# A decoder layer on one core: the shared expert's weights staged in four buffers and converted in attention steps 0 to 3

## The chip, the cores and the metric

The kernel runs on one core of one Trainium2 chip. Its time is the device time of one execution in microseconds (us), lower is better. The core has five engines that run side by side, each with its own list of instructions in a fixed order: PE (matmuls; PEld is its weight load), DVE (vector), ACT (scalar, activations), POOL (GpSimd) and SP, which here only issues DMA transfers. They wait for each other through semaphores.

## The reference, cut to what matters

A pre-layernorm decoder layer on x of 16 x 256 rows of width 256: linear attention, cross attention to 77 context rows, and a mixture of experts with one shared expert.

```
x = x + attn(layernorm(x), W)                       # elu+1 features, KV state per sequence
x = x + xattn(layernorm(x), ctx, ctx, Wq, ..., bv)  # softmax over 77 context rows
x = x + ffn(layernorm(x), ...)
ffn(x) = gelu(x @ Wfc_s + bfc_s) @ Wproj_s + bproj_s           # the shared expert, all rows
       + sum over top-2 of 8 experts of gate * (gelu(x @ Wfc[e] + bfc[e]) @ Wproj[e] + bproj[e])
```

Wfc_s is 256 x 1024 and Wproj_s is 1024 x 256, both float32.

## The kernel before

Each matmul of a float32 value is made from float16 parts. A weight or an activation is scaled and split into a high part (rounded to float16) and a low part (what the rounding left), and three matmuls (high by high, high by low, low by high) take the place of one. So every weight has to be loaded as float32 into a staging buffer, copied by ACT to the high part, and passed once more by DVE, which subtracts the high part from the scaled weight to get the low part.

All weights in their float16 parts live in two large tiles, `w1` and `w2` (named w_parts in the profile). Each has 18 halves of 2048 float16 columns: halves 0 to 15 for the eight experts, halves 16 and 17 for the shared expert. Before an expert's half is filled, its space serves as working memory of the attention phase (`lend`, lines 168 to 176, gives out parts of w1's halves 4 to 7 and 12 to 15 and of w2's halves 4 to 7; a list of attention tiles follows there, all named w_parts in the profile). `words(w, first, n)` is the float32 view of such halves. The two true staging buffers are `stage1` and `stage2` (stage_w in the profile, 4 KB per partition each; `flat_stage`, line 218). They hold the attention's projection matrix first.

The attention phase runs in steps. One step i works at once on several sequences (there are 16, numbered 0 to 15) in a software pipeline: keys, values and queries of sequence i, the attention output of i - 1, the context's keys of i - 2, the scores and softmax of i - 3, the third normalisation of i - 4 and the routing logits of i - 5. Steps run from -2 to 17 (`LAST` is 15) and are written out for each engine in a function `step(i)`; the order in it is the order of the engine's instructions. On PE a step's landmarks are L1480 (state of the linear attention), L1499 (its output, which waits for ACT's copy of the state, L681), L1447 (a turn of the softmax's result, which waits for ACT's exponentials, L711), L1520 (keys and values, twelve matmuls of 512 columns) and L1457 (the weighted values). On DVE the step ends with L1108 (query features) and the next begins with statistics (L965) and the maximum of the scores (L973), on which ACT's exponentials wait. DVE's L994, after PE's L1457, adds the cross attention to the rows.

Steps 0 and 1 hold extra one-time work. ACT in step 0, after the last two activations on the queries (L809, L812), copies the transposed biases and two transposed weights out of PSUM (three times L681) and converts the router's weights (L828); in step 1 it converts the folded attention weight (L831). PE's fold (L1373, L1379) stands in step 1.

The shared expert's four pieces (first and second half of Wfc_s, called (1, 0) and (1, 1); first and second half of Wproj_s, (2, 0) and (2, 1)), 512 KB each, go through the two staging buffers. SP loads the first half of both in step 1 (L452, L454) once the projection matrix is out of the buffers, the second half of Wfc_s in step 6 (L490) and of Wproj_s in step 8 (L493), each after the buffer's earlier piece is split. The table `SPLIT_STEPS` (line 363) says in which step ACT converts which piece: `convert_shared` (L687), one activation of 1024 columns, stands after L812. DVE's `split_shared` (L914) does the low part in two chunks of 512 columns, one at the end of the next step and one at the end of the step after that, so that steps 4 to 11 bear one chunk each:

```
SPLIT_STEPS = {3: (1, 0), 5: (2, 0), 7: (1, 1), 9: (2, 1)}
...
if i - 1 in SPLIT_STEPS:
    split_shared(*SPLIT_STEPS[i - 1], 0)
elif i - 2 in SPLIT_STEPS:
    split_shared(*SPLIT_STEPS[i - 2], 1)
```

The shared expert is first used in step 16, where PE waits for both low parts to be complete. After the attention phase the experts' weights pass through the same staging buffers while the shared expert's blocks run, and then the routed blocks run.

All of SP's transfers go through one hardware queue on 16 DMA engines: rows of x, transposes of the normalised rows (L460, L474), context rows (L499), the rows' stores, the weights, and fills of the buffer of routed rows (L513).

Of the kernel before, what the change touches and what calls it, by code (L numbers as in the profile page):

```python
# [30 lines left out]
ds = bass.ds  # L31
# [15 lines left out]
def decoder_layer(nc, x, ctx_in, attn_w, wq_in, bq_in, wk_in, bk_in, wv_in, bv_in,  # L47
# [3 lines left out]
    E, _, H = fc.shape  # L51
# [6 lines left out]
    NSH = T // BLK  # L58
# [39 lines left out]
    with ExitStack() as stack:  # L98
# [64 lines left out]
        def words(w, first, halves):  # L163

            return w[:, first * 2048:(first + halves) * 2048].bitcast(F32)
# [51 lines left out]

        flat_stage = [stage1[:, :], stage2[:, :, :].rearrange("p c n -> p (c n)")]
        lent_stage = [words(w1, 2 * E - 2 + c, 1) for c in range(2)]

        def stage_of(half):

# [87 lines left out]


        s = {}
        for name in ("proj_loaded0 proj_loaded1 proj_hi proj_lo const_loaded x_loaded ctx_loaded w1_loaded w2_loaded w1_lent w2_lent "
                     "x2_stored pads_stored ones_set ident_set pow_set biasT_done bias_ready sixteen_set wr_hi wr_ready "
                     "sums_step stats_step var_ready rstd_ready xn1_ready xn2_ready xn3_ready "
                     "hi1_ready hi2_ready hi3_ready lo1_ready lo2_ready lo3_ready turned1 turned2 turned3_0 turned3_1 "
                     "shift_ready kv_done q_done expk_ready v_copied expq_ready reluk_ready reluq_ready kfeat_ready qfeat_ready "
                     "state_done state_copied attn_done z_step x1_ready "
                     "wkT_done wqT_done wkT_copied wqT_copied fold_done cols_done fold_hi wv_hi cols_hi fold_ready "
                     "ctxT_done ctxT_hi ctxT_lo k2v2_done key_hi key_ready v2_ready "  # L320
                     "scores_done smax_step smax_ready p_ready rinv_ready pT_done pT_copied pv_done x2_ready "
                     "logits_done top_step below_set w1_hi w2_hi w1_lo w2_lo "
                     "route_step route_iota exp_gate counts_done picked_ready routed rows_sent "
                     "up_done gelu_done g_hi g_hi_act g_ready down_done y_read y_ready "
                     "meta_taken carried meta_loaded xT_loaded0 xT_loaded1 xh_loaded0 xh_loaded1 xh_loaded2 xh_loaded3 x2blk_loaded b2_loaded0 b2_loaded1 "
                     "y_stored0 y_stored1 y_added y_part").split():
            s[name] = sem(name)
# [32 lines left out]
            for i in range(end, B + LAG + 1):  # L360
                step(i)

        SPLIT_STEPS = {3: (1, 0), 5: (2, 0), 7: (1, 1), 9: (2, 1)}

        def stream(eng, body):

# [29 lines left out]
        def in_lent(half):  # L396

            return half < NSH - 2 and half % 2 == 1

        def stage_loads(half):  # L400

            lent = (half + 1) // 2
            return lent if in_lent(half) else 2 + half + 1 - min(lent, NSH // 2 - 1)

        def fetches(G):

# [15 lines left out]
        def _(sp):  # L422
# [19 lines left out]

            def load_half(half, before):

                shared = isinstance(half, int) and half >= 2 * E
                a = w1_shared[half - 2 * E] if shared else w1_half[ds(half, 1)].rearrange("a p f -> p (a f)")
                c = w2_shared[half - 2 * E] if shared else w2_half[ds(half, 1)].rearrange("a p c n -> p (a c) n")
                at, name = flat_stage, "loaded"
                if not shared and in_lent(half):
                    at, name = lent_stage, "lent"  # L450
                sp.wait_ge(s["w1_lo"], before)
                sp.dma_start(at[0], a).then_inc(s["w1_" + name], 16)  # L452
                sp.wait_ge(s["w2_lo"], before)
                sp.dma_start(at[1].rearrange("p (c n) -> p c n", c=4), c).then_inc(s["w2_" + name], 16)  # L454
# [27 lines left out]
                sp.dma_start(tiles_of(x2_dram, b), rows[:, ds(b * TB, TB), 0:D]).then_inc(s["x2_stored"], 16)  # L482

            def step(i):
                if i == 1:
                    sp.wait_ge(s["proj_lo"], 1)
                    load_half(2 * E, 0)
                elif i == 6:
                    sp.wait_ge(s["w1_lo"], 1)
                    sp.dma_start(stage1[:, :], w1_shared[1]).then_inc(s["w1_loaded"], 16)  # L490
                elif i == 8:
                    sp.wait_ge(s["w2_lo"], 1)
                    sp.dma_start(stage2[:, :, :], w2_shared[1]).then_inc(s["w2_loaded"], 16)  # L493
                if i > 0:
                    load_x(i + 3)
                if live(i - 1):
                    b = i - 1
                    sp.wait_ge(s["ctxT_done"], b)
                    sp.dma_start(ctx_sb[0:CK, :], ctx_in[ds(b, 1)].rearrange("b s d -> s (b d)"))\  # L499
                        .then_inc(s["ctx_loaded"], 16)  # L500
                if live(i - 2):
                    turn_norm(1, i - 2)
                if live(i - 3):
                    store_x2(i - 3)
                if live(i + 1):
                    turn_norm(0, i + 1)
                if live(i - 4):
                    turn_third(i - 4)
                if i <= 0:
                    load_x(i + 3)  # L510
                if 1 <= i <= PAD_STEPS:
                    n = i - 1
                    sp.dma_start(rows_dram.rearrange("(n q p) w -> n p q w", p=P, q=PADS * TB)[ds(n, 1)]  # L513
                                 .rearrange("n p q w -> p (n q) w"),
                                 pad_row.rearrange("p (q w) -> p q w", q=1).broadcast_to([P, PADS * TB, ROW]))\
                        .then_inc(s["pads_stored"], 16)
# [162 lines left out]
        def _(act):  # L679
# [2 lines left out]

            def convert_shared(which, half):

                w, stage, name = ((w1, flat_stage[0], "w1"), (w2, flat_stage[1], "w2"))[which - 1]
                act.wait_ge(s[name + "_loaded"], (half + 1) * 16)
                act.activation(w[:, ds((2 * E + half) * 2048, 1024)], stage, ACT.Copy, scale=W_SCALE)\  # L687
                    .then_inc(s[name + "_hi"], 1)

# [71 lines left out]
            def step(i):  # L761
# [54 lines left out]
                elif i == LAST + 2:  # L816
                    gelu(5, E)
                    exp_table()
                if i in SPLIT_STEPS:
                    convert_shared(*SPLIT_STEPS[i])  # L820
                if i == 0:
                    act.wait_ge(s["biasT_done"], 1)
                    copy(bias_cols[:, :], biasT_ps, "bias_ready")
# [57 lines left out]
        def _(dve):  # L881
# [26 lines left out]

            def split_shared(which, half, chunk):

                w, stage, name = ((w1, flat_stage[0], "w1"), (w2, flat_stage[1], "w2"))[which - 1]
                first = (2 * E + half) * 2048 + chunk * 512
                dve.wait_ge(s[name + "_hi"], half + 1)
                op = dve.scalar_tensor_tensor(w[:, ds(first + 1024, 512)], stage[:, chunk * 512:chunk * 512 + 512], W_SCALE,  # L914
# [106 lines left out]
            def step(i):  # L1021
# [84 lines left out]
                if live(i):  # L1106
                    got(dve, "reluq_ready", i)
                    dve.scalar_tensor_tensor(qfeatT, expq, 1.0, qfeatT, ALU.min, ALU.add).then_inc(s["qfeat_ready"], 1)  # L1108
                if i - 1 in SPLIT_STEPS:
                    split_shared(*SPLIT_STEPS[i - 1], 0)  # L1110
                elif i - 2 in SPLIT_STEPS:
                    split_shared(*SPLIT_STEPS[i - 2], 1)
                if i == 1:
                    dve.wait_ge(s["fold_hi"], 1)
                    dve.scalar_tensor_tensor(fold16[:, :, 1, :], fold_ps, A_SCALE, fold16[:, :, 0, :],
# [543 lines left out]
```

## Time and profile before

| what | us |
|---|---|
| median of the runs shown | 764.33 |
| the lowest of them | 763.49 |
| the profiled execution, its own time | 764.01 |
| its span, first to last instruction | 762.2 |
| PE busy in the span | 733.3 (96%) |
| DVE busy | 590.8 (78%) |
| ACT busy | 413.0 (54%) |
| POOL busy | 229.6 (30%) |

The attention phase takes the first 190 us or so of the span. Starts and durations in the profile count from the span's first instruction. Busy shares of PE are modelled ends, so a busy PE need not be at its peak. Where a view says `[0.69 <-ACT w_parts L681]`, the engine stood idle for 0.69 us before this instruction, and what ended the wait is named.

### The profile page before, as it was taken

To read this page: it belongs to the slowest core of one execution; us is meant where nothing else is said; L and a number is where in the kernel's file an instruction comes from. 1 tells how busy PE (TensorE), PEld (TensorE's weight loads), DVE (VectorE), ACT (ScalarE), POOL (GpSimd) and SP (SyncE) were. 2 spreads that over 40 slices of the span, in tenths; PEclk is the share of its full clock that TensorE was granted. 3 is DMA by queue.
4 is the path that set the end of the run, shared out by engine and by line. 5 is a ranking of instruction groups with operands and counts; after the bars stand their busy time and mean duration, and the time that the engine had idled before them with its cause. 6 is when DMAs were issued, how large, how long until landed. Compare 5 with 4: busy or idle time off the path is not lost.

```text
span 762.2 us, 21931 instructions
## 1 busy us (share of the span) xinstructions
PE 733.3 (96%) x6887; PEld 615.8 (81%) x6887; DVE 590.8 (78%) x1800; ACT 413.0 (54%) x937; POOL 229.6 (30%) x221
## 2 busy tenths in 40 slices
PE   3999999999889999999999999999999999999995
PEld 1777677787678888888888888888888888888783
DVE  4589999998878988998776766677666767777774
ACT  3567767666777667667533333333333334555552
POOL 2110110111012076666113323333223333333333
PEclk9999999999999999999999999999999999999999
DMA  5667898965372479998634444444344434344431
GB/s 147 176 160 176 217 216 205 201 163 106 75 187 71 126 241 304 297 300 265 188 52 64 66 71 70 65 59 65 66 72 65 58 66 71 70 75 71 70 69 22
DMA packets 163123, 97.29 MB, mean 128 GB/s; under 512 B 105260, under 2 KB 158408, under 8 KB 163016
## 3 DMA queue, kind: packets, MB, share of 16 engines
q1 hardware_dynamic: 149720, 78.81, 42.1%
q0 software_dynamic: 13296, 17.09, 12.8%
q8 instruction: 63, 1.03, 0.6%
q14 instruction: 44, 0.36, 0.2%
HBM read 38.73 MB, written 36.15 MB: 98 GB/s over the span
## 4 chain that ended last, share of the span: by engine, by line
PE 89%; DVE 4%; DMA 2%; SPq 1%; issue 1%; ACT 1%; POOL 0%; POOLq 0%; DVEq 0%; ACTq 0%
PE bank_kv L1422 9%; PE bank_kv L1423 9%; PE bank_kv L1424 9%; PE bank L1399 6%; PE bank L1401 6%; PE bank L1400 6%; PE bank_st L1401 6%; PE bank_st L1399 6%; PE bank_st L1400 6%; PE bank_kv L1520 5%; PE bank_kv L1415 5%; PE bank_st L1499 4%; PE bank_st L1480 3%; PE bank L1550 2%; PE bank_kv L1416 2%; PE bank L1457 1%
## 5 line engine op out<-in xcount | busy, mean ns | idle before, releaser
L748 ACT ACTIVATE expert_buffers<-bank_st,bias_columns 128x256 f32<-128x256 f32 (+1 forms) x248 | 108.2, 437 | 134.2 <-DVE expert_buffers L1018 73.9
L1422 PE MATMUL bank_kv<-w_parts,expert_buffers 128*128 (+1 forms) x656 | 179.2, 273 | 1.4 <-DVE expert_buffers L1018 1.4
L1424 PE MATMUL bank_kv<-w_parts,expert_buffers 128*128 (+1 forms) x656 | 179.1, 273 | 0.0
L1423 PE MATMUL bank_kv<-w_parts,expert_buffers 128*128 (+1 forms) x656 | 179.1, 273 | 0.0
L748 ACT ACTIVATE expert_buffers<-bank,bias_columns 128x256 f32<-128x256 f32 (+1 forms) x246 | 107.3, 437 | 130.5 <-PE bank L1401 100.4
L1018 DVE SCALAR_TENSOR_TENSOR expert_buffers<-expert_buffers 128x256 f16<-128x256 f32 x328 | 138.8, 424 | 22.0 <-ACT expert_buffers L754 12.4
L1017 DVE TENSOR_SCALAR expert_buffers<-expert_buffers 128x256 f16<-128x256 f32 x260 | 82.2, 316 | 63.2 <-ACT expert_buffers L748 56.3
L669 POOL DMA_INDIRECT out<-expert_buffers,token x71 | 118.2, 1664 | 17.1 <-issue 16.8
L1401 PE MATMUL bank_st<-expert_buffers,w_parts 128*128 128x256 f16 (+1 forms) x368 | 87.1, 248 | 0.0
L1399 PE MATMUL bank<-expert_buffers,w_parts 128*128 128x256 f16 (+1 forms) x368 | 86.9, 248 | 0.2 <-issue 0.2
L1401 PE MATMUL bank<-expert_buffers,w_parts 128*128 128x256 f16 (+1 forms) x368 | 87.0, 248 | 0.0
L1400 PE MATMUL bank<-expert_buffers,w_parts 128*128 128x256 f16 (+1 forms) x368 | 86.9, 248 | 0.0
L1400 PE MATMUL bank_st<-expert_buffers,w_parts 128*128 128x256 f16 (+1 forms) x368 | 86.9, 248 | 0.0
L1399 PE MATMUL bank_st<-expert_buffers,w_parts 128*128 128x256 f16 (+1 forms) x368 | 86.9, 248 | 0.0
L623 POOL TENSOR_TENSOR rstd<-var_eps,minus_half 128x6 f32<-128x6 f32 x21 | 28.8, 1372 | 188.9 <-DVE var_eps L1005 188.9
L666 POOL TENSOR_TENSOR wait_carrier<-minus_half 128x1 f32<-128x1 f32 x46 | 9.1, 197 | 247.8 <-DVE expert_buffers L1282 183.5
L650 POOL DMA_INDIRECT rows_by_expert<-rows,dest_rows x64 | 65.7, 1027 | 51.4 <-ACT expert_buffers L748 23.5
L1422 PEld LDWEIGHTS bank_kv<-w_parts,expert_buffers 128*128 128x128 f16 x656 | 64.3, 98 | 10.3 <-DVE expert_buffers L1018 2.6
L1423 PEld LDWEIGHTS bank_kv<-w_parts,expert_buffers 128*128 128x128 f16 x656 | 64.3, 98 | 7.5
L1424 PEld LDWEIGHTS bank_kv<-w_parts,expert_buffers 128*128 128x128 f16 x656 | 64.3, 98 | 7.5
L1415 PE MATMUL bank_kv<-w_parts,expert_buffers 128*128 x168 | 63.2, 378 | 0.5 <-DVE expert_buffers L1314 0.5
L1520 PE MATMUL bank_kv<-w_parts 128*128 128x512 f16 x192 | 46.6, 395 | 12.0 <-DMA w_parts<-w_parts 12.0
(224 smaller groups left out, 1564.6 us busy)
## 6 DMA issues: line engine op xcount, KB each, us to landing
rows_by_expert<-w_parts SPq DMA_DIRECT2D x12, 795.0 KB, 5.1
stage_w<-in_L_ffn_Wfc SPq DMA_DIRECT2D x9, 512.0 KB, 5.6
stage_w<-in_L_ffn_Wproj SPq DMA_DIRECT2D x9, 512.0 KB, 5.3
rows<-in_x SPq DMA_DIRECT2D x16, 256.0 KB, 4.9
x_residual<-rows SPq DMA_DIRECT2D x16, 256.0 KB, 2.8
expert_buffers<-x_residual SPq DMA_DIRECT2D x16, 256.0 KB, 3.0
out<-expert_buffers SPq DMA_DIRECT2D x16, 256.0 KB, 4.4
w_parts<-in_L_ffn_Wfc SPq DMA_DIRECT2D x7, 512.0 KB, 5.2
```

What stands on the lines that cost most here:

```text
L669: pool.indirect_dma_start(out=out_rows, out_offset=bass.IndirectOffsetOnAxis(ap=token[slot][:, t:t + 1].bitcast(U32), axis=0), in_=ybuf[sl ...
L748: act.activation(spare[:, at], hid_of(c)[:, 0:width(G)], ACT.Gelu_apprx_tanh, bias=bias, scale=UNSCALE).then_inc(s["gelu_done"], 1)
L1017: chain(dve.tensor_scalar(g[:, 0, :], spare, A_SCALE, None, ALU.mult), "g_hi", c + 1 - act_splits(c))
L1018: dve.scalar_tensor_tensor(g[:, 1, :], spare, A_SCALE, g[:, 0, :], ALU.mult, ALU.subtract)\
L1399: pe.matmul(out_f, w_hi, x_hi, start=k == 0, stop=False)
L1400: pe.matmul(out_f, w_hi, x_lo, start=False, stop=False)
L1401: op = pe.matmul(out_f, w_lo, x_hi, start=False, stop=k == DK - 1)
L1415: pe.matmul(y, g[:, 0, :], both, start=f == 0, stop=False, skip_group_check=True)
L1422: pe.matmul(y, g[:, 0, tile(t)], w_hi, start=f == 0 and t == 0, stop=False, skip_group_check=True)
L1423: pe.matmul(y, g[:, 0, tile(t)], w_lo, start=False, stop=False, skip_group_check=True)
L1424: op = pe.matmul(y, g[:, 1, tile(t)], w_hi, start=False, stop=f == FC - 1, skip_group_check=True)
L1520: op = pe.matmul(bank_kv[:, t, :], xnT[0][:, t, a, k, :], proj16[:, k, c, D:3 * D], start=(k, a, c) == (0, 0, 0), stop=(k, a, c) == (DK - ...
```

## The change

The staging of the shared expert moves into four buffers of its own, which are the spaces of halves 0 and 1 in w1 and in w2 (not lent to anyone in the attention phase). SP issues all four loads in step 0, after the load of sequence 3's rows and before everything of step 1, with no wait before them; each has a semaphore of its own. ACT converts (1, 0) in step 0, (2, 0) and (1, 1) in step 1 and (2, 1) in step 2, each time after L812. DVE makes both chunks of each piece in the step after: two chunks at the end of step 1, four at the end of step 2, two at the end of step 3. The loads of steps 1, 6 and 8 go away.

```
+        shared_stage = [[words(w, half, 1) for half in range(2)] for w in (w1, w2)]
...
-        SPLIT_STEPS = {3: (1, 0), 5: (2, 0), 7: (1, 1), 9: (2, 1)}
+        SPLIT_STEPS = {0: ((1, 0),), 1: ((2, 0), (1, 1)), 2: ((2, 1),)}
...
             def step(i):
-                if i == 1:
-                    sp.wait_ge(s["proj_lo"], 1)
-                    load_half(2 * E, 0)
-                elif i == 6:
-                    sp.wait_ge(s["w1_lo"], 1)
-                    sp.dma_start(stage1[:, :], w1_shared[1]).then_inc(s["w1_loaded"], 16)
-                elif i == 8:
-                    sp.wait_ge(s["w2_lo"], 1)
-                    sp.dma_start(stage2[:, :, :], w2_shared[1]).then_inc(s["w2_loaded"], 16)
...
                 if i <= 0:
                     load_x(i + 3)
+                if i == 0:
+                    for half in range(2):
+                        sp.dma_start(shared_stage[0][half], w1_shared[half]).then_inc(s[f"w1_shared{half}"], 16)
+                        sp.dma_start(shared_stage[1][half].rearrange("p (c n) -> p c n", c=4), w2_shared[half])\
+                            .then_inc(s[f"w2_shared{half}"], 16)
...
             def convert_shared(which, half):
-                w, stage, name = ((w1, flat_stage[0], "w1"), (w2, flat_stage[1], "w2"))[which - 1]
-                act.wait_ge(s[name + "_loaded"], (half + 1) * 16)
+                w, stage, name = ((w1, shared_stage[0][half], "w1"), (w2, shared_stage[1][half], "w2"))[which - 1]
+                act.wait_ge(s[f"{name}_shared{half}"], 16)
...
-                if i in SPLIT_STEPS:
-                    convert_shared(*SPLIT_STEPS[i])
+                for which, half in SPLIT_STEPS.get(i, ()):
+                    convert_shared(which, half)
...
-                if i - 1 in SPLIT_STEPS:
-                    split_shared(*SPLIT_STEPS[i - 1], 0)
-                elif i - 2 in SPLIT_STEPS:
-                    split_shared(*SPLIT_STEPS[i - 2], 1)
+                for which, half in SPLIT_STEPS.get(i - 1, ()):
+                    for chunk in range(2):
+                        split_shared(which, half, chunk)
```

(The rest of the diff follows from this: four semaphores are added, `split_shared` reads the new buffers, and the count of earlier loads in `stage_loads` loses its 2.)

The order of the instructions on ACT, end of step 0 and start of step 1, in the kernel before. L809 and L812 are the query activations, L681 copies the biases, two transposed weights and (waiting for state_done) the attention state:

```order
L809 ACTIVATE w_parts<-bank 128x512 [waits q_done]
L812 ACTIVATE w_parts<-bank 128x512
L681 ACTIVATE bias_columns<-bank 128x76 [waits biasT_done]
L681 ACTIVATE w_parts<-bank 128x512 [waits wkT_done]
L681 ACTIVATE w_parts<-bank 128x512 [waits wqT_done]
L828 ACTIVATE w_parts<-w_parts 128x2x8
L681 ACTIVATE w_parts<-bank_st 128x514 [waits state_done]
```

The same place in the changed kernel, where line numbers are four lower (L677 is the copy, L683 the conversion):

```order
L805 ACTIVATE w_parts<-bank 128x512 [waits q_done]
L808 ACTIVATE w_parts<-bank 128x512
L683 ACTIVATE w_parts<-w_parts 128x1024 [waits w1_shared0]
L677 ACTIVATE bias_columns<-bank 128x76 [waits biasT_done]
L677 ACTIVATE w_parts<-bank 128x512 [waits wkT_done]
L677 ACTIVATE w_parts<-bank 128x512 [waits wqT_done]
L824 ACTIVATE w_parts<-w_parts 128x2x8
L677 ACTIVATE w_parts<-bank_st 128x514 [waits state_done]
```

One conversion with a wait for a transfer now stands ahead of the copies, the state's among them.

The order on SP from the transpose for sequence 1 to the transpose for sequence 2, in the changed kernel. L467 are loads of x, L504 and L505 the shared weights, L490 the context rows:

```order
L460 DMA_TRANSPOSE w_parts<-w_parts 128x8x128 [waits q_done,lo1_ready]
L467 DMA rows<-in_x 128x2x256 [waits x_loaded]
L504 DMA w_parts<-in_L_ffn_Wfc_s 128x1024
L505 DMA w_parts<-in_L_ffn_Wproj_s 128x4x256
L504 DMA w_parts<-in_L_ffn_Wfc_s 128x1024
L505 DMA w_parts<-in_L_ffn_Wproj_s 128x4x256
L467 DMA rows<-in_x 128x2x256 [waits x_loaded]
L490 DMA w_parts<-in_ctx 77x256 [waits ctxT_done]
```

The first load of Wfc_s keeps its place in the queue (before, L452 and L454 stood there); the two loads behind it are new there.

## Rows read from the trace of the kernel before

**Rows 1.** The page, part 4: the chain that ended last, shares by engine.

```profile
PE 89%; DVE 4%; DMA 2%; SPq 1%; issue 1%; ACT 1%; POOL 0%; POOLq 0%; DVEq 0%; ACTq 0%
```

**Rows 2.** Windows: stretch, us, busy of PE, PEld, DVE, ACT, POOL, PEclk, DMA share, GB/s.

```profile
100.00:120.00 20.00, 19.92 (x172) 14.47 (x171) 19.51 (x64) 14.47 (x39) 1.43 (x2) 1.00 1.01 229
160.00:180.00 20.00, 20.00 (x187) 15.28 (x186) 18.20 (x61) 14.39 (x35) 2.65 (x2) 1.00 0.59 142
```

**Rows 3.** Timeline of DVE: start, us, engine, line, operation, tiles, [idle before <-releaser].

```profile
168.73 0.32 DVE L973 TENSOR_REDUCE nmax<-bank 128x2 f32<-128x154 f32 x1 [0.29 <-PE bank L1439]
```

**Rows 4.** The chain in order of time, L1520 of six steps, one L914: start, us, what.

```profile
12.01 5.28 PE bank_kv L1520 x12
...
46.77 2.59 PE bank_kv L1520 x12
...
57.62 2.59 PE bank_kv L1520 x12
...
66.07 0.60 DVE w_parts L914
...
69.01 2.59 PE bank_kv L1520 x12
...
159.99 2.59 PE bank_kv L1520 x12
...
171.03 2.59 PE bank_kv L1520 x12
```

**Rows 5.** Timeline of ACT, end of step 0, and the conversion in step 3.

```profile
19.49 0.59 ACT L812 ACTIVATE w_parts<-bank 128x512 f32<-128x512 f32 x1
19.96 0.24 ACT L681 ACTIVATE bias_columns<-bank 128x76 f32<-128x76 f32 x1
...
21.68 0.60 ACT L681 ACTIVATE w_parts<-bank_st 128x514 f32<-128x514 f32 x1 [0.40 <-PE bank_st L1480]
...
53.76 1.06 ACT L687 ACTIVATE w_parts<-stage_w 128x1024 f16<-128x1024 f32 x1
54.71 0.60 ACT L681 ACTIVATE w_parts<-bank_st 128x514 f32<-128x514 f32 x1
```

**Rows 6.** Timeline of PE, the attention output of step 1.

```profile
22.33 2.00 PE L1499 MATMUL bank_st<-w_parts 128*128 128x257 f32 x8 [0.69 <-ACT w_parts L681]
```

**Rows 7.** Timeline of SP, issue of the first shared load.

```profile
21.74 0.42 SPq L452 DMA_DIRECT2D stage_w<-in_L_ffn_Wfc_s  x1
```

**Rows 8.** DMA issues from 21.0 to 24.0: tile, engine, count, KB, us from issue to landing.

```profile
stage_w<-in_L_ffn_Wfc_s SPq DMA_DIRECT2D x1, 512.0 KB, 4.4
stage_w<-in_L_ffn_Wproj_s SPq DMA_DIRECT2D x1, 512.0 KB, 5.5
```

**Rows 9.** Windows of 1 us, columns as in rows 2: before and after PE's stops.

```profile
202.00:203.00 1.00, 0.74 (x4) 0.61 (x5) 1.00 (x4) 0.72 (x3) 0.00 (x0) 0.60 0.03 8
...
205.00:206.00 1.00, 1.00 (x6) 0.87 (x5) 0.00 (x0) 0.99 (x2) 0.00 (x0) 0.69 1.02 197
...
753.00:754.00 1.00, 0.81 (x4) 0.32 (x4) 0.37 (x2) 0.00 (x0) 1.00 (x1) 1.00 0.00 0
...
758.00:759.00 1.00, 0.00 (x0) 0.00 (x0) 0.00 (x0) 0.00 (x0) 0.00 (x0) 0.79 0.07 1
```

**Rows 10.** Timeline of ACT, the last piece of the exponentials in steps 3 and 4.

```profile
45.60 0.20 ACT L711 ACTIVATION_READ_ACCUMULATOR w_parts<-bank,nbias 128x1 f32 x1
...
56.85 0.20 ACT L711 ACTIVATION_READ_ACCUMULATOR w_parts<-bank,nbias 128x1 f32 x1
```

**Rows 11.** The chain in order of time, L1447 of steps 3, 4 and 5.

```profile
46.55 0.22 PE bank L1447 x2
...
57.40 0.22 PE bank L1447 x2
...
68.57 0.44 PE bank L1447 x2
```

**Rows 12.** Timeline of DVE, the cross attention's sum in step 3.

```profile
50.33 0.88 DVE L994 SCALAR_TENSOR_TENSOR rows<-bank,rinv,rows 128x256 f32<-128x256 f32 x2 [0.93 <-PE bank L1457]
```

More of the change, by code:

```diff
@@ L312, in decoder_layer @@
         s = {}
-        for name in ("proj_loaded0 proj_loaded1 proj_hi proj_lo const_loaded x_loaded ctx_loaded w1_loaded w2_loaded w1_lent w2_lent "
+        for name in ("proj_loaded0 proj_loaded1 proj_hi proj_lo const_loaded x_loaded ctx_loaded w1_loaded w2_loaded w1_lent w2_lent w1_shared0 w1_shared1 w2_shared0 w2_shared1 "
                      "x2_stored pads_stored ones_set ident_set pow_set biasT_done bias_ready sixteen_set wr_hi wr_ready "
@@ L402, in stage_loads @@
             lent = (half + 1) // 2
-            return lent if in_lent(half) else 2 + half + 1 - min(lent, NSH // 2 - 1)
+            return lent if in_lent(half) else half + 1 - min(lent, NSH // 2 - 1)
         def fetches(G):
@@ L443, in load_half @@
             def load_half(half, before):
-                shared = isinstance(half, int) and half >= 2 * E
-                a = w1_shared[half - 2 * E] if shared else w1_half[ds(half, 1)].rearrange("a p f -> p (a f)")
-                c = w2_shared[half - 2 * E] if shared else w2_half[ds(half, 1)].rearrange("a p c n -> p (a c) n")
+                a = w1_half[ds(half, 1)].rearrange("a p f -> p (a f)")
+                c = w2_half[ds(half, 1)].rearrange("a p c n -> p (a c) n")
                 at, name = flat_stage, "loaded"
-                if not shared and in_lent(half):
+                if in_lent(half):
                     at, name = lent_stage, "lent"
@@ L909, in split_shared @@
             def split_shared(which, half, chunk):
-                w, stage, name = ((w1, flat_stage[0], "w1"), (w2, flat_stage[1], "w2"))[which - 1]
+                w, stage, name = ((w1, shared_stage[0][half], "w1"), (w2, shared_stage[1][half], "w2"))[which - 1]
                 first = (2 * E + half) * 2048 + chunk * 512
```

## Prediction

> **What bounds the kernel now.** I read the page first: the chain that ended last is PE for 89% and DVE for 4% [rows 1]. That is an average, so the windows by stage came next, because the change touches only the first 190 us. They show two regimes of the attention phase. From 100 to 120 DVE is busy 19.51 of 20 us, from 160 to 180 only 18.20, with PE full in both [rows 2]. The timeline of DVE says the same from the other side: in the late steps its maximum of the scores waits for PE [rows 3], while in steps 5 to 12 the view shows no wait on DVE at all. The chain in order of time then gives the length of a step, from L1520 (keys and values) of one step to that of the next: 57.62 to 69.01 is 11.39 from step 4 to 5; 69.01 to 159.99 is 90.98 for the eight steps from 5 to 13; 159.99 to 171.03 is 11.04 for step 13 to 14, without a chunk of `split_shared` [rows 4]. So steps with a chunk are bound by DVE, and without one PE takes over at 11.04: of the 0.60 that a chunk takes on DVE's chain [rows 4] about 0.35 comes out of the step. Last I read step 0 on ACT, PE, SP and the DMA queue, where the new work goes.
>
> **Part 1: the conversion in step 0 waits for its transfer.** ACT ends L812 and begins the bias copy at 19.96 [rows 5]. In the changed order the conversion of (1, 0) stands between the two and waits for a load that SP issues behind the transpose for sequence 1 and a load of x, where L452 stands now, at 21.74 [rows 7]. That load landed 4.4 after its issue, at 26.14 [rows 8]. So ACT stands from 19.96 to 26.14, 6.18. Then comes the conversion, 1.06 long with the next instruction 0.95 after it [rows 5]. Behind it in ACT's list are the bias copy, two weight copies, the router's weights, and the copy of the attention state, for which PE's L1499 waits: that copy began at 21.68 after 0.40 of idle [rows 5], and L1499 began at 22.33 [rows 6]. PE takes its list in order, so everything of step 1 waits behind L1499; DVE (through L1499 and L1520) and SP's next transpose follow. The shift is 6.18 + 0.95 - 0.40 = 6.7. From below, the transfer cannot have landed before its issue ends at 22.16: 2.7. From above, if the four loads shared the engines to the end: the second load landed at 22.21 + 5.5 = 27.7, 1.6 after the first [rows 8] (22.21 being the issue 0.47 after 21.74), so two more end at 30.9, and the shift is 11.4. I take 6.7, since the two landings read as one transfer after the other.
>
> **Part 2: PE's clock.** PE would stand from its last matmul before 21.7 to L1499 at 29.1, over 7 us. The trace has two stops to compare. At the end PE's last matmuls lie in 753 to 754, and the granted clock is 1.00 until it falls in 758 to 759 (mean 0.79 there, 0.50 after), less than 6 us later; and after short stops around 198 to 202 it stood at 1.2 GHz from within the stretch with mean 0.60 to within that with 0.69, 0.8 + 2 + 0.6 = 3.4 us [rows 9]. So I expect L1499 to begin at 1.2 instead of 2.4 GHz. The price at half speed is half the time spent there: 1.7 for 3.4 us. The nearest row for a start after a long stop is the very first L1520: 5.28 against 2.59 for the same twelve matmuls [rows 4], 2.7 lost (the granted clock is written as 1.00 there, but the duration is that of half speed). From below the cost is zero, if the clock does not fall. I take 2.2, between 1.7 and 2.7. The Trainium skill, "TensorE: Matmul & The Clock Gate", section on HAM oscillation, speaks against this change in the same way: a wait for a DMA long enough lets the clock fall, and the matmuls behind it start cold. By that rule the sum stands as it is here; without it, 2.2 less. The trace agrees with the rule in rows 9.
>
> **Part 3: eight chunks of DVE in steps 1 to 3.** In step 1 two chunks and on ACT two conversions stand before the fold's conversion, about 1.3 us. They lie beside the fold on PE and DVE's wait for L1499 in step 2 and cost nothing; without that cover they would cost 1.3. In step 2 four chunks, 2.4, stand before the maximum of the scores of step 3. ACT's exponentials ended at 45.80, and PE took the result at 46.55 (L1447) [rows 10, 11]: 0.75 of slack. So PE waits 2.40 - 0.75 = 1.65; and L1447 takes 0.44 instead of 0.22 where it had to wait [rows 11]: 1.9. DVE was late by more than PE then, but its L994 waited 0.93 for PE [rows 12], which takes up the rest. In step 3 two chunks, 1.2, against exponentials that end at 57.05 and L1447 at 57.40, 0.35: 0.85 + 0.22 = 1.1. Bounds: 0 below, the full 2.4 + 1.2 above. Together 3.0. The conversion of (2, 1) on ACT in step 2 delays the state's copy by some 0.2, which lies under the wait of L1447.
>
> **Part 4: what is taken away.** Steps 4 to 11 lose their chunk. From step 4 to 5, the PE work is that of step 3 to 4 (routing logits come in only later), so 57.62 - 46.77 = 10.85 instead of 11.39 [rows 4]: -0.5. From 5 to 13, eight steps of 11.04 are 88.32 instead of 90.98: -2.7. Late next is PE itself. From below nothing is gained, if something else holds these steps at 11.39; from above, eight chunks of 0.60 give -4.8. I take -3.2. ACT's four conversions leave steps 3, 5, 7 and 9, where ACT is busy 14.47 of 20 [rows 2]: nothing.
>
> **Part 5: the queues.** SP issues four loads in step 0 instead of two in step 1, about 0.45 each, and none in steps 6 and 8; after them it waits for the rows of sequence 3 in any case. On the DMA engines the rows of sequence 4 and the context of sequence 0 land behind 1 MB more, some 3.2 us later (two loads of 1.6), while their readers in step 2 are late by more through part 1: nothing. If part 1 fell away, this cover would go too, and up to 3 us could show there. From 100 to 120 the DMA engines are full (share 1.01 [rows 2]), and one of the loads that go was there; no wait of PE for a transfer is shown in those steps, so I take nothing.
>
> **The sum.** 6.7 + 2.2 + 1.9 + 1.1 - 0.5 - 2.7 = +8.7. Against the profiled execution's own 764.01 this is 772.7. From step 13 on nothing differs, and what follows is PE's work, so the shift goes to the end. The median of the runs shown is 764.33, 0.3 above: 773.0.
>
> **Rivals.**
> - The clock does not fall: 773.0 - 2.2 = 770.8. For it: the granted clock is written as 1.00 in the first stretch, and the stop is not at the program's end. Against: rows 9.
> - The first load lands with the last: ACT waits till 30.9, +4.7: 777.7. For it: all four are in the queue before the first has landed. Against: the landings of rows 8, one after the other. The Trainium skill, "DMA: Bandwidth & Descriptors", section on queues, rings and completion order, has each engine take its descriptors in ring order, which speaks against this rival; rows 8 agree.
> - Slower by over 2%: the four loads end together and at a slow rate. Some 330 GB/s (512 KB in 1.6 us) underlie the landing at 30.9. At the 142 GB/s that the DMA engines moved from 160 to 180 [rows 2], 2.1 MB take 14.8 from 21.74 and land at 36.5, 10.4 later than 26.14: 783.4. It decides below some 190 GB/s. Against: rows 8 show the faster rate right there.
> - Not slower: ACT's wait is covered, as PE has other work or ACT's list is not what holds L1499. Then parts 1 and 2 go, and +3.0 - 3.2 leaves 764.1; with the chunks of part 3 hidden too, 761.1. For it: ACT is busy only 54% of the span, so it has idle time. Against: L1499 already waits 0.69 for this ACT list [rows 6], and the conversion stands ahead in it.
>
> **How the numbers follow.** Chances: the forecast 0.57, no fall of the clock 0.19, first load with the last 0.13, over 2% slower 0.06, not slower 0.05. The limit of 2%, about what a measurement of this kernel can tell from no change, lies at 749.0 and 779.6. So slower by over 2% is 0.06, faster by over 2% 0.01 (all that is left of the last rival with parts that I do not see), within 2% 0.93. The range: from 768, which holds the rival without the clock's fall with 2.8 less for part 3, to 778.5, which holds the rival of the late landing. Left out are the last two rivals and the rest of their kind, under 2 in 10.
>
> **What would show it.** On ACT, the conversion in step 0 with about 6 us of idle before it, ended by a DMA; PE's L1499 near 29 instead of 22.33, and a granted clock of 0.50 around it; L1447 of step 3 waiting for L711; L1520 starts 11.04 apart from step 5 on, with waits on DVE in steps 5 to 12. The forecast is wrong if the conversion shows no idle, if the steps stay at 11.39, or if L1520 of step 13 does not lie some 9 us later than 159.99.

## The result, and the profile after

The median is 773.16 us for the changed kernel and 763.98 for the kernel before beside it, of four executions each (one of the kernel before is an outlier of 4344.75). The ratio on record is 1.0115, 95% interval [1.0103, 1.0127]; the two medians divided give 1.0120, which lies inside it. The forecast was 773.0, in a range of 768.0 to 778.5. The profiled execution took 772.62 us with a span of 770.9, 8.7 longer than before.

The page's chain that ended last, by engine, changed as follows:

```profile
PE 84%; DVE 6%; DMA 3%; ACT 3%; issue 2%; POOL 0%; SPq 0%; POOLq 0%; DVEq 0%; ACTq 0%
```

PE had 89% [rows 1]; what it lost went to DMA, ACT and DVE. Where that is, the timelines of step 0 say. ACT after the query activations (start, us, engine, line, tiles, idle before and releaser), to be held against [rows 5]:

```profile
19.48 0.59 ACT L808 ACTIVATE w_parts<-bank 128x512 f32<-128x512 f32 x1
25.79 1.06 ACT L683 ACTIVATE w_parts<-w_parts 128x1024 f16<-128x1024 f32 x1 [5.72 <-DMA w_parts<-in_L_ffn_Wfc_s]
26.75 0.22 ACT L677 ACTIVATE bias_columns<-bank 128x76 f32<-128x76 f32 x1
...
27.93 0.61 ACT L677 ACTIVATE w_parts<-bank_st 128x514 f32<-128x514 f32 x1
```

The conversion waits 5.72 us for its load, and the copy of the attention state, which PE's next instruction needs, comes at 27.93 instead of 21.68. On PE (L1494 was L1499, L1515 was L1520; against [rows 6]):

```profile
19.73 1.90 PE L1475 MATMUL bank_st<-w_parts 128*128 128x257 f32 x8
28.59 3.41 PE L1494 MATMUL bank_st<-w_parts 128*128 128x257 f32 x8 [6.96 <-ACT w_parts L677]
31.84 2.75 PE L1515 MATMUL bank_kv<-w_parts 128*128 128x512 f16 x12
```

L1494 starts 6.26 later than before (28.59 against 22.33), and its eight matmuls take 3.41 instead of 2.00. Windows of 1 us give the reason (stretch, us, busy of PE, PEclk, DMA share, GB/s):

```profile
23.00:24.00 1.00, 0.00 (x0) 1.00 1.25 288
24.00:25.00 1.00, 0.00 (x0) 0.83 0.87 336
25.00:26.00 1.00, 0.00 (x0) 0.50 0.92 304
...
30.00:31.00 1.00, 1.00 (x4) 0.50 0.45 138
31.00:32.00 1.00, 1.00 (x5) 0.76 0.00 0
32.00:33.00 1.00, 1.00 (x6) 1.00 0.00 0
```

PE's last matmul of step 0 ended at 21.63, the clock fell to 1.2 GHz between 24 and 25, PE started again at 28.59, and full speed came back between 31 and 32. From L1494's start to L1515's are 3.25 us instead of 1.84: the clock's price in this execution is 1.41.

The four loads, one DMA issue each in the order of SP (KB, us from issue to landing):

```profile
w_parts<-in_L_ffn_Wfc_s SPq DMA_DIRECT2D x1, 512.0 KB, 4.0
w_parts<-in_L_ffn_Wproj_s SPq DMA_DIRECT2D x1, 512.0 KB, 5.5
w_parts<-in_L_ffn_Wfc_s SPq DMA_DIRECT2D x1, 512.0 KB, 6.3
w_parts<-in_L_ffn_Wproj_s SPq DMA_DIRECT2D x1, 512.0 KB, 7.3
```

Issued at 21.72, 22.24, 22.72 and 23.26, they landed at about 25.7, 27.7, 29.0 and 30.6: one after the other, the first hardly touched by the three behind it (4.0 from issue to landing, 4.4 with one behind it in [rows 8]).

The chain in order of time then shows what became of the steps (against [rows 4] and [rows 11]; L1442 was L1447):

```profile
32.00 2.59 PE bank_kv L1515 x12
...
55.93 0.44 PE bank L1442 x2
56.38 2.59 PE bank_kv L1515 x12
...
68.37 2.59 PE bank_kv L1515 x12
...
80.03 2.76 PE bank_kv L1515 x12
...
91.23 2.59 PE bank_kv L1515 x12
...
168.49 2.59 PE bank_kv L1515 x12
...
190.56 2.59 PE bank_kv L1515 x12
```

Three waits on PE's timeline belong to it:

```profile
55.93 0.44 PE L1442 MATMUL bank<-ident,w_parts 128*77 128x128 f32 x2 [1.54 <-ACT w_parts L707]
...
67.93 0.44 PE L1442 MATMUL bank<-ident,w_parts 128*77 128x128 f32 x2 [0.92 <-ACT w_parts L707]
...
80.03 2.76 PE L1515 MATMUL bank_kv<-w_parts 128*128 128x512 f16 x12 [0.80 <-DMA w_parts<-w_parts]
```

The first two are DVE's chunks in steps 2 and 3, seen through ACT: L707, the exponentials, waits for DVE's maximum (L969, L970), which stands behind the chunks (L910). For the first of the two waits:

```profile
51.55 2.49 DVE L910 SCALAR_TENSOR_TENSOR w_parts<-w_parts 128x512 f16<-128x512 f32 x4
...
55.16 0.33 ACT L707 ACTIVATE w_parts<-bank,nbias 128x77 f32<-128x77 f32 x1 [2.82 <-DVE nbias L970]
```

The third was not in the forecast: a transpose, issued by SP at 74.69, landed 5.3 us later, while the one issued at 62.70 for the step before took 3.2. From step 6 to 13 DVE waits for PE in every step, as in this line; in the kernel before L994 has this wait from step 13 on, and none in steps 5 to 12:

```profile
94.79 0.88 DVE L990 SCALAR_TENSOR_TENSOR rows<-bank,rinv,rows 128x256 f32<-128x256 f32 x2 [0.33 <-PE bank L1452]
```

How far the changed kernel is behind, by the start of keys and values (L1515 minus L1520 in the two chains; before, steps 1 and 15 start at 24.33 and 182.06). The row at 80.03 is 0.17 longer than its fellows (2.76 against 2.59), because the chain enters L1515 at its very start there and not through L1442; here and below such a row is taken as starting 0.17 later, so that like stands against like:

| at | forecast, us behind | measured |
|---|---|---|
| step 1 | 8.9 | 7.67 |
| step 3 | 10.8 | 9.61 |
| step 4 | 11.9 | 10.75 |
| step 5 | 11.4 | 11.19 |
| step 13 | 8.7 | 8.50 |
| step 15 | 8.7 | 8.50 |
| end of the span | 8.7 | 8.7 |

### The profile page after: what moved, and what is told of

Same layout as the page of the kernel before. It is cut to its first block, busy times and chain, and to the rows that moved or that the text cites. A ratio compares the mean times of both kernels' runs of the same rounds, so it can differ in the third digit from the quotient of the medians.

```text
span 770.9 us, 21930 instructions
## 1 busy us (share of the span) xinstructions
PE 731.4 (95%) x6887; PEld 615.5 (80%) x6887; DVE 592.5 (77%) x1800; ACT 413.8 (54%) x937; POOL 229.5 (30%) x221
## 4 chain that ended last, share of the span: by engine, by line
PE 84%; DVE 6%; DMA 3%; ACT 3%; issue 2%; POOL 0%; SPq 0%; POOLq 0%; DVEq 0%; ACTq 0%
PE bank_kv L1417 8%; PE bank_kv L1419 8%; PE bank_kv L1418 8%; PE bank_kv L1515 5%; PE bank L1394 5%; PE bank L1396 5%; PE bank_st L1396 5%; PE bank_st L1394 5%; PE bank L1395 5%; PE bank_st L1395 5%; PE bank_kv L1410 5%; PE bank_st L1494 4%; PE bank_st L1475 3%; PE bank_kv L1411 2%; PE bank L1545 2%
## 5 line engine op out<-in xcount | busy, mean ns | idle before, releaser
L1515 PE MATMUL bank_kv<-w_parts 128*128 128x512 f16 x192 | 46.6, 395 | 12.9 <-DMA w_parts<-w_parts 12.9
```

The source lines that it names most:

```text
L1515: op = pe.matmul(bank_kv[:, t, :], xnT[0][:, t, a, k, :], proj16[:, k, c, D:3 * D], start=(k, a, c) == (0, 0, 0), stop=(k, a, c) == (DK - ...
```

## Experiments

The theory: the slowdown is ACT's wait in step 0 for a load that is issued too late, plus the half-speed matmuls behind it; the moved chunks on DVE cost in steps 2 and 3 what they give back in steps 4 to 12. The rivals put the cost on the pile of chunks, on the order in which the loads land, or on the loads' traffic. Each ratio is to executions of the kernel before beside that run; their median is 764.97 us for the first four experiments below, 764.22 for the late conversions and 764.62 for the other three.

**The loads one step earlier (`e1_early_loads`).** All else as in the change.

```
-                if i == 0:
+                if i == -1:
                     for half in range(2):
                         sp.dma_start(shared_stage[0][half], ...)
```

> The changed kernel with one thing moved: SP issues the four shared loads in step -1, after the load of sequence 2's rows, when the DMA queue is idle (it moved nothing from 13 to 20 us), instead of in step 0. Theory (the wait of ACT's first conversion for its transfer holds PE's L1494, and through the idle PE also its clock): the conversion starts at once after the query activations near 20.0, L1494 starts near 22.9 instead of 28.6 (one conversion, 0.95, less the 0.40 that ACT idled there), the clock stays at 2.4 GHz in that stretch; 6.26 - 0.55 = 5.7 and 1.4 come off: 773.2 - 7.1 = 766.1 median. Rival (the loss is the eight chunks of DVE in steps 1 to 3, and the wait in step 0 is made up later): the time stays within 1 us of 773. Rival (the early loads collide with the start): L1515 of step 0 begins later than 12.05 and less than 7 us come off.

Measured: 764.97 us, ratio to before 1.0001 [0.999, 1.0012]. The conversion and PE's L1494, from the two timelines:

```profile
19.26 1.09 ACT L683 ACTIVATE w_parts<-w_parts 128x1024 f16<-128x1024 f32 x1
...
22.10 2.00 PE L1494 MATMUL bank_st<-w_parts 128*128 128x257 f32 x8 [1.28 <-ACT w_parts L677]
```

No wait for a DMA, and L1494 at full speed. L1442 still waits 1.53 and 0.92 in steps 3 and 4, so the pile is where it was. The slowdown is the lateness of the loads; everything else in the change comes to zero, within the interval of about 0.9 us either way. The time is 1.1 below the expected 766.1. In the profiles 0.8 of that is PE's start, which varies without any edit (last section): L1475 of step 0 begins at 18.92 here and at 19.73 in the changed kernel.

**The piece converted first is loaded last (`e2_first_load_last`).**

```
-                    for half in range(2):
...
+                    for which, half in ((1, 0), (0, 1), (1, 1), (0, 0)):
```

> The changed kernel with the order of the four loads turned, so that the piece that ACT converts first is loaded last. Theory (the four loads are served one after the other, and ACT waits for its own one): its landing goes from 25.8 to that of the fourth, 30.5, the wait grows by 4.7, the loss of the clock stays at 1.4, and the median goes from 773.2 to 777.9. Rival (the loads share the engines and end together): no landing moves by over 1 us, and the time stays within 1 us of 773.2.

Measured: 780.12 us, ratio 1.0193 [1.0173, 1.0213].

```profile
31.04 1.06 ACT L684 ACTIVATE w_parts<-w_parts 128x1024 f16<-128x1024 f32 x1 [12.07 <-DMA w_parts<-in_L_ffn_Wfc_s]
...
33.84 3.80 PE L1495 MATMUL bank_st<-w_parts 128*128 128x257 f32 x8 [13.46 <-ACT w_parts L678]
37.43 3.72 PE L1516 MATMUL bank_kv<-w_parts 128*128 128x512 f16 x12
```

L1495 starts 5.25 later than in the changed kernel, so the wait is for the landing itself, and landings follow the order of issue. The Trainium skill, "DMA: Bandwidth & Descriptors", section on queues, rings and completion order, has each engine take its descriptors in ring order; both orders of issue agree with it here. More than that came from the clock: now the twelve matmuls after L1495 ran at half speed too (3.72 against 2.75).

**Matmuls that keep PE busy through the wait (`e3_filler_matmuls`).** They write a bank that is overwritten before it is read.

```
+                    if i == 1:
+                        for _ in range(31):
+                            pe.matmul(bank_kv[:, 0, :], proj16[:, 0, 0, 0:P], proj16[:, 0, 0, D:3 * D], start=True, stop=True)
                     got(pe, "state_copied", b)
```

> The changed kernel with 31 matmuls of 512 columns more on PE in step 1, before its wait for the copied state (0.216 us each, 6.7 us; their results are overwritten by the next keys and values). They fill the stop of 6.96 us. Theory (1.4 us of the loss is PE's clock, which fell to 1.2 GHz in the stop and made L1494 3.41 long instead of 2.00): the granted clock stays at 1.00 from 20 to 35, L1494 starts near 28.6 as in the changed kernel and takes 2.0, and the median goes from 773.2 to 771.8. Rival (L1494 is long for another reason, or the lost time is made up behind it): 773.2.

Measured: 771.27 us, ratio 1.0087 [1.0066, 1.0108].

```profile
20.27 6.85 PE L1492 MATMUL bank_kv<-w_parts 128*128 128x512 f16 x31
28.24 2.00 PE L1497 MATMUL bank_st<-w_parts 128*128 128x257 f32 x8 [1.11 <-ACT w_parts L677]
```

Windows of 1 us around the restart (stretch, us, busy of PE, PEclk, DMA share, GB/s):

```profile
27.00:28.00 1.00, 0.12 (x1) 1.00 1.02 346
28.00:29.00 1.00, 0.76 (x4) 1.00 1.07 382
```

With PE busy up to 1.11 us before L1497, the granted clock stays at 1.00 in all windows around it, and the eight matmuls take 2.00. The stall itself remains: ACT's conversion waits 6.41. So the clock is a cost by itself, and the stop of PE its cause. The Trainium skill, "TensorE: Matmul & The Clock Gate", section on HAM oscillation, has the matmuls behind a long wait for a DMA start throttled; with and without the stop, the trace agrees.

**DVE's chunks back in steps 4 to 11 (`e4_late_low_parts`).** Loads and conversions as in the change.

```
+        LOW_STEPS = {3: (1, 0), 5: (2, 0), 7: (1, 1), 9: (2, 1)}
...
-                for which, half in SPLIT_STEPS.get(i - 1, ()):
-                    for chunk in range(2):
-                        split_shared(which, half, chunk)
+                if i - 1 in LOW_STEPS:
+                    split_shared(*LOW_STEPS[i - 1], 0)
+                elif i - 2 in LOW_STEPS:
+                    split_shared(*LOW_STEPS[i - 2], 1)
```

> The changed kernel with DVE's chunks put back: loads and ACT's conversions as in the changed kernel, but one chunk of the low parts in each of steps 4 to 11, as in the kernel before. Theory (DVE's share of the change is a loss of 3.1 in steps 2 and 3, and a gain of 2.2 after them): L1515 of step 3 and 4 are late by 7.7 like that of step 2, and stay so to the end; L1515 from step 5 on lie 11.39 apart again; the median is 763.9 + 7.7 = 771.7, or up to 1.5 below the changed kernel's 773.2. Rival (the chunks in steps 1 to 3 lie beside the wait and cost nothing): the time is 2 us or more above 773.2, since the gain in steps 4 to 11 goes.

Measured: 773.93 us, ratio 1.0111 [1.0094, 1.0128], no different from the change, and not the 771.7 that was expected.

```profile
29.38 3.79 PE L1496 MATMUL bank_st<-w_parts 128*128 128x257 f32 x8 [7.78 <-ACT w_parts L678]
32.97 3.69 PE L1517 MATMUL bank_kv<-w_parts 128*128 128x512 f16 x12
```

The time of this run decides nothing on the chunks, since another term moved: the clock cost 2.7 here (3.59 from L1496 to L1517 instead of 1.84, and 0.94 in L1517), 1.3 more than in the changed kernel's profile. Its chain does say something: L1517 starts at 56.68, 67.53, 78.92, 169.90 and 191.97 in steps 3, 4, 5, 13 and 15, which is 9.91 behind the kernel before in every one. With the chunks back, the rise in steps 3 and 4 and the return after them are both gone. The next two runs settle the clock's part and the time.

**The changed kernel once more (`e6_changed_again`).** No edit.

> The changed kernel once more, unaltered, to see how much the clock's fall around L1494 of step 1 costs in another execution. Theory A (the stall by the transfer is fixed, the clock's loss varies between 1.4 us, as in the first profile of this kernel, and 2.8, as with the late first load): conversion begins at 25.5 to 26.6, the loss at half speed 1.4 to 2.8 us, time 772 to 774, ratio 1.010 to 1.013. Rival B (the loss is fixed for this kernel): again 1.4 with L1494 at 3.41 us and L1515 at its usual 2.59.

Measured: 774.68 us, ratio 1.0118 [1.0102, 1.0134]; the profiled execution took 776.0.

```profile
28.84 3.79 PE L1494 MATMUL bank_st<-w_parts 128*128 128x257 f32 x8 [7.45 <-ACT w_parts L677]
32.43 3.56 PE L1515 MATMUL bank_kv<-w_parts 128*128 128x512 f16 x12
```

The stall is the same within 0.3 us, but L1515 is slow as well: 1.75 + 0.81 = 2.6 lost instead of 1.41, by the same program. PE's windows of this run show where: the clock was still 0.50 from 33 to 34, where the first profile had 1.00.

```profile
33.00:34.00 1.00, 1.00 (x4) 0.50 0.00 0
34.00:35.00 1.00, 1.00 (x6) 0.97 0.00 0
```

So one profile's value for the clock's price is one draw.

**Early loads and DVE's chunks in steps 4 to 11 (`e7_early_late_low`).** The edits of the first and the fourth experiment together: the comparison with the first isolates the chunks, without stall or clock.

> The four loads in step -1 and DVE's chunks back in steps 4 to 11; ACT's conversions stay in steps 0 to 2 as in the change. Theory A (apart from the stall and the clock, the change is the pile of chunks in steps 2 and 3, +3.1, against the faster steps 4 to 13, -2.3): L1515 steps 11.39 apart up to step 12, L1515 of step 15 within 0.5 us of the kernel before, and up to 0.8 us below the run with early loads and piled chunks; ratio 0.999 to 1.001. Rival B (spreading the chunks costs more than piling them): L1515 of step 15 more than 1 us later than with the piled chunks, ratio over 1.002. Rival C (ACT's early conversions cost something by themselves in steps 1 and 2): the shift appears at L1515 of steps 2 and 3 already.

Measured: 764.72 us, ratio 1.0006 [0.9997, 1.0015]. With the chunks piled it was 1.0001 [0.999, 1.0012], so the pile makes no difference in sum that these runs could tell; the table at the end of this section shows why.

**Loads as in the change, conversions later (`e8_late_convert`).** Chunks in steps 4 to 11 by the fourth experiment's edit; beyond that only the conversions move.

```
-        SPLIT_STEPS = {0: ((1, 0),), 1: ((2, 0), (1, 1)), 2: ((2, 1),)}
+        SPLIT_STEPS = {1: ((1, 0), (2, 0)), 2: ((1, 1), (2, 1))}
```

> The four loads stay in step 0 as in the change, but the first conversions move one step back (both first halves in step 1, both second halves in step 2) and DVE's chunks to steps 4 to 11, so nothing waits in step 0 for a load and there is no stall to cover what the loads do to others. Theory A (what was costed at nothing because other readers are late too, is nothing: rows of sequence 4, the context and the transpose for sequence 2 land in time behind 1 MB more): L1494's counterpart of step 1 at about 22.3, L1515 of step 15 within 0.5 us of the kernel before, ratio 0.999 to 1.001. Rival B (the cover goes and the loads' traffic shows): L1515 of step 2 waits for the transpose of step 2, whose turn comes behind the loads, or DVE's statistics of step 2 for rows of sequence 4, 1 to 3 us, ratio 1.001 to 1.004. Rival C (a conversion in step 1 still waits for a transfer that lands at 30.5): a wait of ACT for a load in step 1 or 2.

Measured: 764.56 us, ratio 1.0003 [0.999, 1.0015]. What the loads still do to others, on DVE (statistics of the rows of sequence 4) and PE (turn of the context, attention output of step 3):

```profile
33.15 0.75 DVE L962 BATCH_NORM_STATS2 stats<-rows 128x6 f32<-128x256 f32 x2 [0.52 <-DMA rows<-in_x]
...
33.18 0.35 PE L1488 MATMUL bank<-ident,w_parts 77*128 77x77 f32 x2 [0.37 <-DMA w_parts<-in_ctx]
...
44.74 2.00 PE L1496 MATMUL bank_st<-w_parts 128*128 128x257 f32 x8 [1.08 <-ACT w_parts L678]
```

The first two are traces of 1 MB more in the queue: 0.52 and 0.37, and step 1 to 2 is as long as before (12.17 from one start of keys and values to the next on PE's timeline, in both kernels). The third is two conversions in one step on ACT, ahead of the state's copy, the change's pattern again but with a price of about a microsecond. The equal time hides it: on PE's timeline step 2 starts 0.93 ahead of the kernel before (35.41 against 36.34), by PE's earlier start (last section), and step 3 0.20 behind (46.80 against 46.60), so 1.13 goes there.

**The work put into idle places (`e5_gaps`).** Loads in step -1; on ACT the conversions stand ahead of waits, and on DVE the chunks do, in steps 0 to 2 (`SPLIT_STEPS` is emptied, and its loop at the end of DVE's step goes):

```
-                if i == 0:
+                if i == -1:
...
+                if i == 1:
+                    convert_shared(2, 0)
+                    convert_shared(1, 1)
                 if live(i + 1) and i != -1:
                     norm_first(i + 1)
...
+                if i == 0:
+                    convert_shared(1, 0)
+                elif i == 2:
+                    convert_shared(2, 1)
                 if live(i):
                     got(act, "kv_done", i)
...
+                if i == 1:
+                    low_shared(2, 0)
                 if live(i + 2) and i > 0:
                     sums(i, 0, i + 2, len(sums_of) == 1)
...
+                if i == 2:
+                    low_shared(1, 1)
                 if live(i - 1):
                     b = i - 1
                     got(dve, "attn_done", b)
...
+                if i == 0:
+                    low_shared(1, 0)
+                elif i == 2:
+                    low_shared(2, 1)
                 if live(i):
                     got(dve, "reluk_ready", i)
```

(`low_shared` is both chunks of a piece.)

> The four loads in step -1, ACT's conversions put before waits in which it stood idle in the trace (step 0 ahead of kv_done, step 1 ahead of norm_first, step 2 ahead of kv_done), and DVE's eight chunks put where DVE waited for PE in steps 0 to 2. Theory A (the change's cost is where the work was put, its gain the 2.5 to 2.7 us of steps 5 to 13 at 11.04 instead of 11.39): no stall in step 0, no wait of L1442 of 1.5 us in step 3, L1515 of step 13 near 157 instead of 159.99, and a time about 3 us below the kernel before, ratio 0.996. Rival B (the time of the attention phase is given back in the tail, where PE waits for DVE): L1515 of step 15 is 3 us earlier, the time the same as before, ratio 0.999 to 1.000. Rival C (the places are not idle: the work moves waits of PE in steps 0 to 2): ratio 1.000 to 1.003, with L1494 or L1515 of steps 1 to 3 later than in the kernel before.

Measured: 760.78 us, ratio 0.9947 [0.9935, 0.996]: the fastest of all, faster than both kernels. On PE's timeline the turn of the softmax (L1458 here) of steps 3 and 4 shows no wait:

```profile
45.75 0.38 PE L1458 MATMUL bank<-ident,w_parts 128*77 128x128 f32 x2
...
56.60 0.38 PE L1458 MATMUL bank<-ident,w_parts 128*77 128x128 f32 x2
```

And its chain reaches step 13 3.61 us ahead of [rows 4], step 15 as much:

```profile
67.95 2.76 PE bank_kv L1531 x12
...
156.38 2.59 PE bank_kv L1531 x12
...
178.45 2.59 PE bank_kv L1531 x12
```

From step 5 to 13 it gains 2.72 and from 4 to 5 0.25. Of the rest, 0.62 is there at step 1 already, from PE's first matmuls (last section). The spans differ by 3.2 (759.0 against 762.2), as the stretch from step 15 to the end is 580.55 here and 580.14 before, so 0.4 of the 3.61 is lost there. The ratio makes it 4.0; the last section says what is in the difference.

The runs without the late load side by side, by the chain's start of keys and values, us behind the kernel before:

| run | step 1 | 3 | 4 | 5 | 13 | 15 |
|---|---|---|---|---|---|---|
| early loads, chunks piled | -0.23 | 1.70 | 2.84 | 2.51 | -0.20 | 0.39 |
| early loads, chunks in 4 to 11 | 0.55 | 0.72 | 0.72 | 0.78 | 0.78 | 0.78 |
| idle places | -0.62 | -0.64 | -0.64 | -0.89 | -3.61 | -3.61 |

The first row shows the pile's rise (3.07 from step 1 to 4) and its return (3.04 from step 4 to 13); the 0.59 between 13 and 15 is a late transpose in step 14 (issued at 166.10, 5.1 to landing). In the second row no step moves by more than 0.23 after step 1. In the third there is only the return. The chain's rows behind the rise and the return, first of the piled, then of the spread chunks:

```profile
60.46 2.59 PE bank_kv L1515 x12
...
159.79 2.59 PE bank_kv L1515 x12
```

```profile
47.49 2.59 PE bank_kv L1517 x12
...
160.77 2.59 PE bank_kv L1517 x12
```

## Why the prediction was right

The forecast of 773.0 holds, and by its own mechanism: the runs place the slowdown in step 0, as a wait for a transfer and then the clock. Removing the late load takes away the whole 1.15%. Its terms were less exact than their sum; that the sum came so near is in part luck.

- **Part 1, the wait for the transfer (6.7): 6.26.** The first load landed 4.0 after its issue, not 4.4 as before, so the conversion began at 25.79 instead of 26.14. In the run with the late first load the wait grew by 5.25 through the landing alone, which settles which wait ended last. Over four profiles with this order of loads the conversion began at 25.44 to 26.59, so the bound from above (11.4) was far from it.
- **Part 2, the clock (2.2, between 1.7 and 2.7): 1.41 in the profile after, 2.6 in another execution of the same kernel, 2.7 in two variants.** The step that failed is the choice of 1.7 as the lower end: it was taken from one stop in the tail, and a price of 1.4 lies below it. The value taken lies inside what several executions show.
- **Part 3, the pile (1.9 and 1.1): L1442 waits 1.54 and 0.92 in the changed kernel.** With L1442's 0.44 instead of 0.22 that is 1.76 and 1.14; step 1 to 3 is longer by 1.94 in all. The slack read from ACT's exponentials and L1447 was the right subtraction. Step 1 to 2 takes 12.16 on PE's timeline against 12.17 before, so the two chunks and two conversions of step 1 cost nothing, as said.
- **Part 4, what is taken away (-0.5, then -2.7): +0.44, then -2.69.** Seven steps from 91.23 to 168.49 are 77.26, 11.04 each, as read from step 13 to 14 of the kernel before. Step 4 to 5 is the miss: L1515's wait of 0.80 for a late transpose turned a gain into a loss. The second profile of the same kernel waits 0.67 there and the run with the late first load 0.81, so it was no accident of one execution. In the run with the fillers that transpose took 4.0, PE did not wait, and the step was 10.85 (66.61 to 77.46), as forecast; in the early-loads run it took 4.5, and the step was 11.06. So the term was right where no transfer held PE; what failed is that part 5 put waits of PE for transfers at nothing.
- **Part 5, the queues (nothing): nothing from the four loads, but 0.80 from the transpose of step 5, counted under part 4.** The reservation that up to 3 us could show without part 1 fell: with the conversions moved away, waits of 0.52 and 0.37 for transfers are all that appears, and step 1 to 2 is as long as before.
- **Rivals.** A clock that does not fall was put at 770.8; kept up by force, it is 771.27. A first load that lands with the last was put at 777.7; the run that makes it so gave 780.12, with a landing 5.25 later, not 4.7, and 2.7 for the clock, not 2.2. Neither was the case in the change. Nor were the other two: the last of the four loads landed at 30.6, not 36.5, and nothing covered ACT's wait, as L1494 waited 6.96 for ACT.

At steps 5 and 13 the forecast was 0.2 too high: the stall and the clock were 1.2 too large together, and step 4 to 5 was 0.9 too small. The two errors cancel, and that is luck: another execution of the same kernel paid 1.2 more for the clock.

## What to carry to other kernels

Staging work earlier pays only if its data are there: an instruction with a wait for a transfer, put ahead of another engine's next input in an in-order list, passes its wait on (5.72 us on ACT became 6.26 on PE here), and a stop of that length on PE costs a second time through the clock (1.41 to 2.7 for stops of 7 us and more). Issue the load a step before its first use, and put the use ahead of a wait that the engine has anyway. Here the same four pieces converted in steps 0 to 2 cost 1.15%, nothing, or gained 0.5%. Between the first two only the step of the loads differs; the gain has the conversions and DVE's chunks moved as well, and these two were not tried apart.

## What the runs showed that was not expected

- **The clock's price varies between executions of one kernel:** 1.41 and 2.6 us for a stop that ended at 28.59 and 28.84. In the first, full speed was back between 31 and 32, in the second between 34 and 35.
- **So does PE's start.** The first twelve matmuls of keys and values took 5.28 us in the profile before [rows 4] and 4.03 to 5.28 in the nine others, with the granted clock written as 1.00 in all. That shifts step 1 by up to a microsecond without any edit, as in the table above.
- **Transposes (L460) take 3.0 to 6.3 us from issue to landing,** in the kernel before too, mostly without PE waiting. The one for step 5 took 3.2 there and 3.3 in the run with the late conversions, but 4.0 to 5.3 in the eight other profiles. PE waits for it 0.80 and 0.67 in the two profiles of the changed kernel, in the second of them also 0.47 in step 10; one in step 14 of the early-loads run took 5.1. What makes one late was not tried.
- **The fall of the clock behind the attention phase [rows 9] comes in some executions only:** of the ten profiles it is in those of the kernel before, the late first load, the changed kernel's second and the early loads with spread chunks. It is absent in the changed kernel's first, where the stretch from step 15 to the end is no shorter for it: 580.34 against 580.14.
- **The times of one kernel go with the mean granted clock of the execution.** Beside the run of the idle places the kernel before took 764.1 us on average in eight executions at 0.996 and 0.997, and 765.1 in nine at 0.993 to 0.995. All five executions of the idle places were at 0.996 or 0.997; against like ones the gain is 3.3, near the 3.2 of the spans, and not 4.0. All eleven with the late conversions were at 0.996; against like ones beside them (763.6) their 764.5 is 0.9 slower, which is the price that the equal medians hide.
